# An eight-core graph network kernel: two row chunks interleaved over the first sixteen tiles, with the first tile loaded ahead of x

## The chip, the cores and the metric

The kernel runs on 8 cores of one Trainium2 chip, all with the same program on their own data, and the cores do not talk to each other. The metric is device time in microseconds of the slowest core.

## The reference

N is 4096, D is 128. Each core makes 512 of the 4096 output rows, but it needs the whole first stage for that, so every core computes the first stage for all rows, beginning with its own.

```
ax = a @ x ;  h = ax + (1 + eps) * ax ;  3 times: h = relu(h @ W[i].T + b[i])
x = x + concat(conv(layernorm(x), adj), conv(x2, adj)) @ Wm.T + bm      # first stage, two branches
x = x + ffn on the 2047 highest of 4096 rows of layernorm(x)            # router
x = x + where(adj < 1, exp(-(1/adj - 1)^2 / 0.5), 0) @ (layernorm(x) @ W + B)
x = x + mixture of 8 experts, 2 per row, on layernorm(x)
```

## The kernel before

The first stage is some 70% of the span and the part that the change touches. It multiplies adj (64 MB in f32) with two right sides, the normalized x (branch 0, "x1") and x2 (branch 1). To keep f32 accuracy each operand is split into a high part (f32r) and a low part (the rest), and a product is three matmuls: high by high, high by low, low by high (`split3`, L1212 to L1214).

The rows of adj are worked in NC = 8 chunks of 512. A chunk needs NU1 = 16 adj tiles of 128 x 1024 (512 KB), so there are 128 tiles, and the PE work of one of them is called a unit: 2 blocks x 2 branches x 3 matmuls = 12 matmuls of 512 columns. A chunk's sums stand in two PSUM banks (6 and 7 for even chunks, 0 and 1 for odd ones). Tile n of the sequence passes these steps, each in its engine's own in-order queue:

- SP issues the load into `raw[n % 4]` (L332) when the low part of tile n - 4 is made.
- ACT makes the high part `ahi[n % 4]` (`hi`, L559), when the tile has landed and unit n - 4 is done.
- DVE makes the low part `alo[n % 4]` (`lo`, L814).
- PE runs unit n (`main1`, `branch1`).

The right side is made in the shadow of chunk 0, in eight groups of 4 blocks. Unit p of chunk 0 needs group p // 2. x and x2 are loaded in five pieces XG, of 4, 4, 8, 8 and 8 blocks. For a piece of x DVE makes the statistics (`x_stats`, L820, L823), POOL the scale (`x_scale`, L415 to L419: rs_v, nmr, rs_y, nmr). For a group ACT makes x2's high part (L541), then normalizes x1 (L549, four instructions) and makes its high part (L552), and POOL makes both low parts (L424, L430). In ACT's queue, two high parts of tiles follow each group. In POOL's queue the order is scale of a piece, x2 low, x1 low of its groups. After the last group POOL splits the layers' weights (L443 to L455).

When a chunk c - 1 has its sums, three layers and a merge follow during chunk c. ACT copies the sums (`sums_high`, after the high part of tile 2 of the chunk), DVE makes their low part (`sums_low`, after tile 3), PE runs the layers after units 2, 5 and 8 (`LAYER_AT`; 3 matmuls for each branch) and the merge after unit 11 (`MERGED_AT`; 16 matmuls of 128 columns, L1257). ACT takes each layer out after tiles 6, 9 and 12, DVE makes the low parts after 7 and 10. Then DVE adds the residual and takes statistics (after tile 15), POOL computes the scale (`scale(c)`, L460), and DVE's norm, state, router and statistics follow at tiles 2, 8, 9 and 13 of the next chunk.

Beside this, in every chunk: three more adj tiles (`sens`) are loaded by SP at tiles 4, 5 and 6 and worked on by DVE and ACT; up to three of the experts' weight blocks are loaded (`stage`, at tiles 7, 8, 11), split by POOL (L484, L486) and stored again (L321, L322, at tiles 10, 12, 14, where SP waits for POOL's split). POOL's queue splits the blocks of a chunk and then runs `scale(c)`.

## Time and profile before

| | us |
|---|---|
| three runs | 586.19, 586.46, 601.64 |
| median | 586.46 |
| the profiled execution | 588.12 |
| spans of its cores | 579.1 to 586.4 |
| PE, DVE, ACT, POOL busy on core 1 | 553.1, 422.4, 349.8, 175.5 |

All the rows are of core 1, the slowest of the profiled execution, where they don't name another. Times count from the start of the span. A row of a timeline has the start, the duration, the engine, the line, the operation, its output and inputs, and in brackets how long the engine had been idle before and what ended that. Merged instructions have one row with a count (x2). A PE record is longer than the distance to the next one, since matmuls overlap; distances between starts are the price. SPq is the issuing of DMAs by SP; its duration is not that of the transfer.

### The profile page before, as it was taken

Reading aid. Unit: us, or ns where it says so; the run is one execution under the profiler, and the core shown is the slowest. Engines: PE = TensorE matmul, PEld = TensorE weight load, DVE = VectorE, ACT = ScalarE, POOL = GpSimd, SP = SyncE. Lnnn points to the kernel's source line nnn. Section 1 sums busy time; section 2 is a strip of 40 time slices with the busy share of each in tenths; the row PEclk is TensorE's granted clock in tenths of the full one; section 3 lists DMA queues with packets and bytes.
Section 4 is the critical chain, followed back from the end, with each engine's and each line's share of the span. In section 5 each row is a group of like instructions: output and inputs, shape, how many; then the busy total and the mean of one; then the engine's idle time right before and its main releaser. Section 6 shows DMA issues by size and latency. Waiting matters only on the chain.

```text
span 586.4 us, 7137 instructions; the slowest of 8 cores (579.1 to 586.4 us)
## 1 busy us (share of the span) xinstructions
PE 553.1 (94%) x2461; PEld 439.7 (75%) x2461; DVE 422.4 (72%) x803; ACT 349.8 (60%) x513; POOL 175.5 (30%) x170
## 2 busy tenths in 40 slices
PE   2698989999999999899999999999998999998997
PEld 2477868887888888688888888888764666887775
DVE  4474778669868866786896686565659688847886
ACT  4767476648658655665775654464254667646653
POOL 4777933104004000400300140030212322214683
PEclk9989999999999999799999999999999999998999
DMA  8985889998898989959887878573079402900000
GB/s 244 321 232 193 246 262 253 295 280 252 253 280 277 242 264 279 226 164 294 305 250 205 307 234 261 193 227 142 2 216 312 190 1 90 327 15 1 2 1 18
DMA packets 36868, 119.53 MB, mean 204 GB/s; under 512 B 3936, under 2 KB 4704, under 8 KB 36704
## 3 DMA queue, kind: packets, MB, share of 16 engines
q1 hardware_dynamic: 36832, 119.08, 66.5%
q8 instruction: 19, 0.31, 0.2%
q14 instruction: 17, 0.14, 0.1%
HBM read 102.03 MB, written 17.04 MB: 203 GB/s over the span
## 4 chain that ended last, share of the span: by engine, by line
PE 68%; DVE 14%; DMA 6%; ACT 5%; POOL 3%; issue 2%; SPq 1%; ACTq 0%; POOLq 0%; DVEq 0%
PE bank L1212 20%; PE bank L1213 19%; PE bank L1214 19%; DMA raw<-adj_tiles_dram 6%; DVE alo L814 3%; PE bank L1257 2%; ACT ahi L559 2%; PE bank L1290 2%; PE bank L1389 2%; ACT hT L549 2%; DVE XU L1090 1%; DVE mparts L901 1%; PE bank L1247 1%; DVE rs_t L785 1%; POOL rs_y L417 1%
## 5 line engine op out<-in xcount | busy, mean ns | idle before, releaser
L814 DVE TENSOR_TENSOR alo<-raw,ahi 128x1024 fp32r<-128x1024 f32 x128 | 169.9, 1332 | 109.1 <-ACT ahi L559 108.7
L1212 PE MATMUL bank<-ahi,xhi 128*128 128x512 f32 x512 | 204.9, 400 | 16.7 <-DVE alo L814 16.7
L559 ACT ACTIVATE ahi<-raw 128x1024 fp32r<-128x1024 f32 x128 | 134.8, 1057 | 134.6 <-PE bank L1214 98.2
L1213 PE MATMUL bank<-alo,xhi 128*128 128x512 f32 x512 | 202.1, 395 | 0.0
L1214 PE MATMUL bank<-ahi,xlo 128*128 128x512 f32 x512 | 201.3, 393 | 0.0
L1212 PEld LDWEIGHTS bank<-ahi,xhi 128*128 128x128 f32 x512 | 97.7, 191 | 39.8 <-DVE alo L814 18.3
L1214 PEld LDWEIGHTS bank<-ahi,xlo 128*128 128x128 f32 x512 | 97.7, 191 | 21.1
L1213 PEld LDWEIGHTS bank<-alo,xhi 128*128 128x128 f32 x512 | 97.7, 191 | 20.9 <-issue 0.7
L484 POOL TENSOR_TENSOR phi<-stage,cp 128x512 fp32r<-128x512 f32 x16 | 21.1, 1321 | 134.7 <-DMA stage<-moe_w_dram 134.7
L460 POOL TENSOR_SCALAR rs_v<-mv 128x4 f32<-128x4 f32 x7 | 3.4, 481 | 144.7 <-DVE mv L853 144.7
L531 POOL TENSOR_TENSOR hlo<-hfull,hhi 128x512 fp32r<-128x512 f32 (+1 forms) x24 | 31.5, 1340 | 16.1 <-ACT hhi L732 16.0
L486 POOL TENSOR_TENSOR plo<-stage,phi 128x512 fp32r<-128x512 f32 x16 | 29.5, 1846 | 1.3
L1389 PE MATMUL bank<-wt,VM 128*128 128x256 f32 x128 | 28.6, 380 | 1.1 <-ACT VM L692 1.0
L1290 PE MATMUL bank<-hT,wp 128*128 128x512 f32 x64 | 29.5, 599 | 0.0
L628 ACT ACTIVATE ms<-bank,wp 128x512 f32<-128x512 f32 x42 | 27.6, 673 | 1.9 <-PE bank L1214 1.9
L901 DVE TENSOR_TENSOR mparts<-ms,mparts 128x512 fp32r<-128x512 f32 x28 | 28.0, 1038 | 0.0
L1389 PEld LDWEIGHTS bank<-wt,VM 128*128 128x128 f32 x128 | 23.9, 190 | 5.1 <-issue 2.1
L467 POOL TENSOR_TENSOR zp<-zT,zp 128x512 fp32r<-128x512 f32 x8 | 10.4, 1297 | 46.3 <-ACT zp L586 46.3
L1212 PE MATMUL bank<-mparts,gparts 128*128 128x512 f32 x42 | 17.7, 422 | 5.8 <-DVE mparts L901 5.8
L595 ACT ACTIVATE hT<-bank,wp 128x512 f32<-128x512 f32 x32 | 19.9, 711 | 3.5 <-PE bank L1214 3.5
L831 DVE SCALAR_TENSOR_TENSOR sens<-sens 128x1024 f32<-128x1024 f32 x16 | 19.5, 1219 | 3.3 <-DMA sens<-adj_tiles_dram 3.3
L837 DVE SCALAR_TENSOR_TENSOR sens<-sens 128x1024 f32<-128x1024 f32 x16 | 20.6, 1286 | 0.0
(232 smaller groups left out, 809.0 us busy)
## 6 DMA issues: line engine op xcount, KB each, us to landing
raw<-adj_tiles_dram SPq DMA_DIRECT2D x128, 512.0 KB, 6.2
sens<-adj_tiles_dram SPq DMA_DIRECT2D x16, 512.0 KB, 9.1
sens_dram<-sens SPq DMA_DIRECT2D x16, 512.0 KB, 6.7
wt<-sens_dram SPq DMA_DIRECT2D x8, 1024.0 KB, 11.1
stage<-moe_w_dram SPq DMA_DIRECT2D x16, 256.0 KB, 10.1
parts_dram<-phi SPq DMA_DIRECT2D x16, 256.0 KB, 5.1
parts_dram<-plo SPq DMA_DIRECT2D x16, 256.0 KB, 6.5
w1hi<-parts_dram SPq DMA_DIRECT2D x4, 512.0 KB, 21.2
```

Of the source, the lines that this page charges most:

```text
L484: pool.tensor_tensor(hi, src, zero, ALU.add).then_inc(whi_ready, 1)
L486: pool.tensor_tensor(lo, src, hi.bitcast(f32), ALU.subtract).then_inc(wlo_ready, 1)
L531: pool.tensor_tensor(hlo[e % 2][:, k, h], hfull[e % 2][:, k, h], hhi[e % 2][:, k, h].bitcast(f32), ALU.subtract).then_inc(hlo_ready, 1)
L559: act.activation(ahi[n % R1][:, :], raw[n % A1][:, :], ACT.Copy).then_inc(hi_ready, 1)
L628: act.activation(ms[:, b, :], bank[2 + b][:, :], ACT.Relu, bias=wp[:, a:a + 1]).then_inc(m_ready, 1)
L814: dve.tensor_tensor(alo[n % R1][:, :], raw[n % A1][:, :], ahi[n % R1][:, :].bitcast(f32), ALU.subtract).then_inc(lo_ready, 1)
L901: dve.tensor_tensor(mlo[b], ms[:, b, :], mhi[b].bitcast(f32), ALU.subtract).then_inc(mlo_ready, 1)
L1212: pe.matmul(dst, whi, mhi, start=start, stop=False)
L1213: pe.matmul(dst, whi, mlo, start=False, stop=False)
L1214: return pe.matmul(dst, wlo, mhi, start=False, stop=stop)
L1290: pe.matmul(down_bank(f)[:, :], wp1[:, a:a + D], hidden(f)[:, k, :], start=k == 0, stop=k == HB - 1).then_inc(down_done, 1)
L1389: last = pe.matmul(bank[(2, 0)[h]][:, HALF[h]], VM[:, i * CT + t, :], wt[i][:, t, HALF[h]], start=i == 0 and t == 0, stop=i == NC - 1 and ...
```

## The change

The order in which tiles are used becomes a list, `ORDER`: the first sixteen places alternate between chunk 0 and chunk 1, tile pairs 0 to 7 of each, then come pairs 8 to 15 of chunk 0 (places 16 to 23), pairs 8 to 15 of chunk 1 (places 24 to 31), and then chunks 2 to 7 as before. So x group g is first needed at place 4g for g up to 3, and at 16, 18, 20, 22 for the others. Everything that was placed by chunk and tile is now placed by n: the layers of chunk 0 after units 26, 29 and 32, its merge after 35, those of chunk 1 at 37, 40, 43 and 46, from chunk 2 on as before. The work of DVE behind the merge moves along with it.

SP issues tile 0 first, then x2 piece 0, x piece 0, tiles 1 and 2, pieces 1 of both, and the later pieces behind tiles 3, 4, 7, 8, 11 and 12. ACT makes x2 high of group 0, then the high parts of tiles 0, 1 and 2, then x1 high of group 0; groups 1 to 5 stand ahead of tiles 3, 6, 9, 12 and 14, groups 6 and 7 ahead of tile 16. DVE takes the statistics of pieces 1 to 4 after the low parts of tiles 2, 4, 8 and 12 and scales the first layer's weights after tile 17. PE runs branch 1 of three units and then branch 0 of the three, where it did so with two. POOL's queue is not changed. Left out of the diff below are the removed lines of DVE's placing, and edits that only rename an argument.

```diff
@@ -57,8 +57,15 @@
-    LAYER_AT = (2, 5, 8)
-    MERGED_AT = {c: (11 if c < NC - 1 else 10) for c in range(1, NC)}
+    FRONT = NU1 // 2
+    ORDER = [(n % 2, n // 2) for n in range(2 * FRONT)] + [(c, p) for c in range(2) for p in range(FRONT, NU1)]
+    ORDER += [(c, p) for c in range(2, NC) for p in range(NU1)]
+    HEAD = 3
+    ENDS = {c + 1: ORDER.index((c, NU1 - 1)) + 1 for c in range(NC)}
+    BASE = {c: {1: ENDS[1], 2: ENDS[2] + 3}.get(c, NU1 * c) for c in range(1, NC)}
+    LAYERS = {BASE[c] + p: (c, i) for c in range(1, NC) for i, p in enumerate((2, 5, 8))}
+    MERGES = {BASE[c] + (11 if c < NC - 1 else 10): c for c in range(1, NC)}
+    assert ALL1 == len(ORDER)
@@ -321,32 +328,28 @@
-            load_x(0)
-            load_x2(0)
+            X_AT, X2_AT = {3: 2, 7: 3, 11: 4}, {4: 2, 8: 3, 12: 4}
-                    sp.dma_start(raw[n % A1][:, :], adj_tiles[n, :, :]).then_inc(adj_in[n % A1], 16)
-                    if n == 1:
+                    tile = ORDER[n][0] * NU1 + ORDER[n][1]
+                    sp.dma_start(raw[n % A1][:, :], adj_tiles[tile, :, :]).then_inc(adj_in[n % A1], 16)
+                    if n == 0:
+                        load_x2(0)
+                        load_x(0)
+                    if n == 2:
-                        load_x(2)
-                    if n == 3:
-                        load_x2(2)
-                    if n == 4:
-                        load_x(3)
-                    if n == 5:
-                        load_x2(3)
-                    if n == 6:
-                        load_x(4)
-                    if n == 7:
-                        load_x2(4)
-                    if n == 9:
+                    if n in X_AT:
+                        load_x(X_AT[n])
+                    if n in X2_AT:
+                        load_x2(X2_AT[n])
+                    if n == 13:
-                    if n == 10:
+                    if n == 14:
@@ -615,7 +617,7 @@
-                        act.wait_ge(unit_done, c * NU1)
+                        act.wait_ge(unit_done, ENDS[c])
@@ -630,17 +632,20 @@
-            LOG_AT, RECIPROCAL_AT, LAYER_OUT_AT = {5: 0, 7: 1, 8: 2}, {10: 0, 11: 1, 13: 2}, {6: 0, 9: 1, 12: 2}
+            LOG_AT, RECIPROCAL_AT = {5: 0, 7: 1, 8: 2}, {10: 0, 11: 1, 13: 2}
+            SUMS_HIGH_AT = {BASE[c] + 2: c for c in range(1, NC)}
+            LAYER_OUT_AT = {BASE[c] + p: (c, i) for c in range(1, NC) for i, p in enumerate((6, 9, 12))}
-                    hi(c, p)
+                    n = c * NU1 + p
+                    hi(n)
-                    if p == 2:
-                        sums_high(c)
-                    if p in LAYER_OUT_AT:
-                        layer_out(c, LAYER_OUT_AT[p])
+                    if n in LAYER_OUT_AT:
+                        layer_out(*LAYER_OUT_AT[n])
+                    if n in SUMS_HIGH_AT:
+                        sums_high(SUMS_HIGH_AT[n])
@@ -649,19 +654,21 @@
-            x2_high(0)
-            hi(0, 0)
-            hi(0, 1)
-            x1_high(0)
-            x2_high(1)
-            hi(0, 2)
-            x1_high(1)
-            hi(0, 3)
-            for g in range(2, NC):
+            def x_high(g):
-                hi(0, 2 * g)
-                hi(0, 2 * g + 1)
+            X_HIGH_AT = {3: 1, 6: 2, 9: 3, 12: 4, 14: 5}
+            x2_high(0)
+            for n in range(HEAD):
+                hi(n)
+            x1_high(0)
+            for n in range(HEAD, NU1):
+                if n in X_HIGH_AT:
+                    x_high(X_HIGH_AT[n])
+                hi(n)
+            for g in range(6, NC):
+                x_high(g)
@@ -900,36 +906,44 @@
+            MASK_AT, SQUARE_AT = {4: 0, 5: 1, 6: 2}, {11: 0, 12: 1, 14: 2}
+            SUMS_LOW_AT = {BASE[c] + 3: c for c in range(1, NC)}
+            LAYER_LOW_AT = {BASE[c] + p: (c, i) for c in range(1, NC) for i, p in ((1, 7), (2, 10))}
+            BIAS_AT = {**{BASE[c] + 12: c for c in range(1, NC)}, BASE[NC - 1] + 5: NC}
+            RESIDUAL_AT = {BASE[c] + (15 if c < NC - 1 else 13): c for c in range(1, NC)}
+            NORM_AT = {BASE[c] + 18: c for c in range(1, NC - 1)}
+            STATE_AT = {BASE[c] + 24: c for c in range(1, NC - 1)}
+            ROUTER_AT = {BASE[c] + 25: c for c in range(1, NC - 1)}
+            STATS_AT = {BASE[c] + 29: c for c in range(1, NC - 1)}
+                    n = c * NU1 + p
+                    lo(n)
+                    if n in NORM_AT:
+                        norm_of(NORM_AT[n])
+                    if n in STATE_AT:
+                        state(STATE_AT[n])
+                    if n in ROUTER_AT:
+                        router(ROUTER_AT[n], x3[:, :, :])
+                    if n in STATS_AT:
+                        stats_before(STATS_AT[n])
+                    if n in SUMS_LOW_AT:
+                        sums_low(SUMS_LOW_AT[n])
+                    if n in LAYER_LOW_AT:
+                        layer_low(*LAYER_LOW_AT[n])
+                    if n in BIAS_AT:
+                        with_bias(BIAS_AT[n])
+                    if n in RESIDUAL_AT:
+                        residual(RESIDUAL_AT[n])
+                        stats_of(RESIDUAL_AT[n])
+                    if n == NU1 + 1:
+                        scale_first_layer()
@@ -951,29 +965,22 @@
+            def scale_first_layer():
+            X_STATS_AT = {2: 1, 4: 2, 8: 3, 12: 4}
-            lo(0, 0)
-            lo(0, 1)
-            x_stats(1)
-            x_stats(2)
-            for p in range(2, 5):
-                lo(0, p)
-            x_stats(3)
-            lo(0, 5)
-            lo(0, 6)
-            x_stats(4)
-            for p in range(7, 13):
-                lo(0, p)
-            dve.wait_ge(rw_in, 16)
-            dve.tensor_scalar(scale12[:, :], R("eps"), 1.0, 1.0, ALU.add, ALU.add).then_inc(consts_v, 1)
-            dve.wait_ge(consts_v, 1)
-            dve.wait_ge(wp_in, 32)
-            for b in range(2):
-                dve.tensor_scalar(gnnw[b][0], gnnw[b][0], scale12[:, b:b + 1], None, ALU.mult).then_inc(w0_scaled, 1)
-            for p in range(13, NU1):
-                lo(0, p)
+            for n in range(NU1):
+                lo(n)
+                if n in X_STATS_AT:
+                    x_stats(X_STATS_AT[n])
@@ -1224,12 +1232,12 @@
-            def main1(c, p):
-                pe.wait_ge(lo_ready, c * NU1 + p + 1)
-                last = branch1(c, p, 1)
-                if p == NU1 - 1:
+            def main1(n):
+                pe.wait_ge(lo_ready, n + 1)
+                last = branch1(n, 1)
+                if ORDER[n][1] == NU1 - 1:
-                branch1(c, p, 0).then_inc(unit_done, 1)
+                branch1(n, 0).then_inc(unit_done, 1)
@@ -1299,34 +1307,32 @@
-            for p in range(2):
-                pe.wait_ge(lo_ready, p + 1)
-                branch1(0, p, 1)
-            for p in range(2):
-                branch1(0, p, 0).then_inc(unit_done, 1)
-            for p in range(2, NU1):
-                main1(0, p)
-            pe.wait_ge(wp_in, 32)
+            for n in range(HEAD):
+                pe.wait_ge(lo_ready, n + 1)
+                branch1(n, 1)
+            for n in range(HEAD):
+                branch1(n, 0).then_inc(unit_done, 1)
+            for n in range(HEAD, ALL1 - R1):
+                main1(n)
+                if n == NU1:
+                    pe.wait_ge(wp_in, 32)
+                    pe.wait_ge(consts, 4 + CT)
+                if n in LAYERS:
+                    layer(*LAYERS[n], 1)
+                    layer(*LAYERS[n], 0)
+                if n in MERGES:
+                    merge(MERGES[n], (1, 0)).then_inc(merge_done, 1)
-            pe.wait_ge(consts, 4 + CT)
-            for c in range(1, NC):
-                for p in range(NU1 if c < NC - 1 else NU1 - R1):
-                    main1(c, p)
-                    if p in LAYER_AT:
-                        layer(c, LAYER_AT.index(p), 1)
-                        layer(c, LAYER_AT.index(p), 0)
-                    if p == MERGED_AT[c]:
-                        merge(c, (1, 0)).then_inc(merge_done, 1)
-            for p in range(NU1 - R1, NU1):
-                pe.wait_ge(lo_ready, ALL1 - NU1 + p + 1)
-                last = branch1(NC - 1, p, 1)
+            for n in range(ALL1 - R1, ALL1):
+                pe.wait_ge(lo_ready, n + 1)
+                last = branch1(n, 1)
-            for p in range(NU1 - R1, NU1):
-                branch1(NC - 1, p, 0).then_inc(unit_done, 1)
-                if p < NU1 - 1:
-                    last_layer(p - NU1 + R1, 1)
+            for n in range(ALL1 - R1, ALL1):
+                branch1(n, 0).then_inc(unit_done, 1)
+                if n < ALL1 - 1:
+                    last_layer(n - ALL1 + R1, 1)

```

## Rows read from the trace of the kernel before

**Rows 1.** The page, busy time and share of each engine.
```profile
PE 553.1 (94%) x2461; PEld 439.7 (75%) x2461; DVE 422.4 (72%) x803; ACT 349.8 (60%) x513; POOL 175.5 (30%) x170
```

**Rows 2.** All cores: span and mean granted TensorE clock of two of them.
```profile
core 1: 586.4 us, clock 0.985
...
core 4: 581.3 us, clock 0.990
```

**Rows 3.** Chain of waits: start, us, what; merges after units 27, 91 and 107.
```profile
106.24 1.78 PE bank L1257 x16
...
312.04 1.78 PE bank L1257 x16
...
361.60 1.78 PE bank L1257 x16
```

**Rows 4.** Timeline of PE: first unit, warm-up's end, units 4 and 16, a layer.
```profile
10.37 0.80 PE L1212 MATMUL bank<-ahi,xhi 128*128 128x512 f32 x1 [10.37 <-DVE alo L814]
...
13.95 0.43 PE L1214 MATMUL bank<-ahi,xlo 128*128 128x512 f32 x1
...
28.55 0.80 PE L1212 MATMUL bank<-ahi,xhi 128*128 128x512 f32 x1 [3.99 <-DVE alo L814]
...
66.33 0.39 PE L1212 MATMUL bank<-ahi,xhi 128*128 128x512 f32 x1
...
137.60 0.50 PE L1212 MATMUL bank<-mparts,gparts 128*128 128x512 f32 x1 [0.94 <-DVE mparts L901]
```

**Rows 5.** Timeline of POOL: scales of pieces 0 and 2, x2 low, first weight split.
```profile
5.21 0.23 POOL L415 TENSOR_SCALAR rs_v<-mv 128x4 f32<-128x4 f32 x1 [2.15 <-DVE mv L823]
...
7.11 1.26 POOL L424 TENSOR_TENSOR xlo<-VM,xhi 128x512 fp32r<-128x512 f32 x1
...
20.18 1.11 POOL L415 TENSOR_SCALAR rs_v<-mv 128x8 f32<-128x8 f32 x1
...
23.44 0.21 POOL L419 TENSOR_TENSOR nmr<-nmr,rs_y 128x8 f32<-128x8 f32 x1
...
83.23 1.98 POOL L484 TENSOR_TENSOR phi<-stage,cp 128x512 fp32r<-128x512 f32 x1 [10.85 <-DMA stage<-moe_w_dram]
```

**Rows 6.** Timeline of ACT: high part of tile 0, x1 high, tile 27.
```profile
8.00 1.06 ACT L559 ACTIVATE ahi<-raw 128x1024 fp32r<-128x1024 f32 x1 [2.55 <-DMA raw<-adj_tiles_dram]
...
10.31 1.63 ACT L549 ACTIVATE hT<-XU,nmr,rs_y 128x128 f32<-128x128 f32 x4
11.98 0.63 ACT L552 ACTIVATE xhi<-hT 128x512 fp32r<-128x512 f32 x1
...
94.77 1.06 ACT L559 ACTIVATE ahi<-raw 128x1024 fp32r<-128x1024 f32 x1 [1.43 <-DMA raw<-adj_tiles_dram]
```

**Rows 7.** Timeline of DVE: statistics of pieces 0 and 3, low parts of tiles 3, 27.
```profile
3.83 0.87 DVE L820 BATCH_NORM_STATS2 bn<-XU 128x6 f32<-128x128 f32 x4 [2.87 <-DMA XU<-x_dram]
...
19.63 1.54 DVE L814 TENSOR_TENSOR alo<-raw,ahi 128x1024 fp32r<-128x1024 f32 x1 [1.21 <-ACT ahi L559]
...
28.42 1.63 DVE L820 BATCH_NORM_STATS2 bn<-XU 128x6 f32<-128x128 f32 x8
30.08 0.64 DVE L823 BATCH_NORM_AGGREGATE mv<-bn 128x2 f32<-128x6 f32 x8
...
95.86 1.71 DVE L814 TENSOR_TENSOR alo<-raw,ahi 128x1024 fp32r<-128x1024 f32 x1 [1.01 <-ACT ahi L559]
```

**Rows 8.** Timeline of SP's issues: tile 27, then tiles 43 and 44.
```profile
87.77 0.45 SPq L332 DMA_DIRECT2D raw<-adj_tiles_dram  x1
...
137.87 2.62 SPq L332 DMA_DIRECT2D raw<-adj_tiles_dram  x2
```

**Rows 9.** Stretches: busy us of each engine (instructions), PEclk, DMA share, GB/s.
```profile
29.00:44.00 15.00, 15.00 (x55) 11.83 (x55) 11.03 (x35) 10.41 (x20) 11.42 (x9) 0.82 0.85 231
44.00:58.00 14.00, 12.33 (x55) 9.85 (x54) 6.95 (x7) 10.55 (x18) 10.40 (x10) 1.00 0.60 203
...
88.00:103.00 15.00, 15.00 (x67) 12.32 (x67) 13.21 (x11) 9.98 (x13) 5.71 (x4) 1.00 1.01 253
```

39 lines of the change are left out of this document (11 added, 28 removed).

## The prediction, before the changed kernel was run
> **What bounds the kernel now.** I read the page first: PE is busy 94% of the span, DVE 72% [rows 1]. The rows of all cores come next: the page's core 1 spans 586.4 us, the next longest 581.3, so core 1 carries about 5 us of its own [rows 2]. The median of the runs, 586.46, lies 1.7 us under the profiled execution's 588.12 and beside core 1's span; I work out a difference on core 1's trace and take it off the median.
>
> The chain of waits gives the price of the work. Between two merges of the steady part lie 49.56 us [rows 3]: a merge of 1.78, 192 matmuls of 16 units and 18 of three layers. So a matmul costs (49.56 - 1.78) / 210 = 0.2275 us, a unit (12) 2.73, a layer of both branches (6) 1.37. The merge at 106.24 follows unit 27, so unit 27 started at 103.5. Ahead of it PE has 27 units and 3 layers, 77.8 us; from its first matmul at 10.37 that reaches 88.2, so 15.3 us are lost in the front. This is what the change can win; the work behind is PE-bound and shifts whole.
>
> PE's timeline shows the largest piece [rows 4]: a wait of 3.99 ahead of unit 4 at 28.55, and after it a low clock (mean 0.82 from 29 to 44 us, that is 0.18 x 15 = 2.7 us lost [rows 9]). It comes from a chain through three in-order queues: x statistics (DVE), scale (POOL), x1 high (ACT), and in ACT's queue the next tile's high part stands behind the x group [rows 5 to 7].
>
> **The change part by part.**
>
> *First tile ahead of x.* SP issues tile 0, x2 group 0, x group 0. The same three transfers had landed before the first high part at 8.00 [rows 6]; in the old order x was used at 3.83 [rows 7]. As x is now the last of the three, I take it at 8.0. From the use of x to the end of POOL's x2 low (7.11 + 1.26) it took 4.5 us [rows 5, 7]: first matmul at 12.5, where it was 10.37. That is the lower bound. But POOL's small operations now run while DVE makes the low parts of tiles 0 and 1. rs_v took 0.23 with DVE free (5.21) and 1.11 beside a low part (20.18) [rows 5]. Two such meetings add 1.8, so 14.3; three would give 15.2. I take 14.3: the start is 3.9 us later, and no work lies over it.
> The Trainium skill (SBUF — State Buffer, "SBUF: two separate sides") says that a VectorE operation with two SBUF inputs and a GpSimd operation take one shared port pair as an exclusive lock for the whole instruction. By that rule each small POOL operation issued behind a low part waits it out and the start is at 14.3; if both only shared the bandwidth it would be near 12.5. This case's row agrees with the lock: the slow rs_v ended at 21.29, the low part of 19.63 at 21.17 [rows 5, 7].
>
> *Head of three, alternation, an x group every third or fourth unit.* Branch 1 of units 0 to 2, then branch 0: 36 matmuls, 8.2 us, plus 1.5 for the cold start (nine matmuls in the 3.6 us from 10.37 to 13.95 [rows 4]): PE is through at 24.0, and through units 3 to 5, which need only x groups 0 and 1, at 32.2. ACT makes x group 2 ahead of the high part of tile 6. From nmr of group 0 at 13.0: x1 high 2.3 (15.3), POOL x1 low 1.3 and scale of group 1 1.9 (18.7 with their starts), x1 high 2.3 (21.0), high and low part of tile 3 (23.4), low part of tile 4 (24.6), statistics of 8 blocks 2.3 (26.9, as 28.42 to 30.72), scale of 8 blocks 3.5 (30.5, as 20.18 to 23.65), x1 high 2.3 (32.8), both parts of tile 6 2.4: 35.2 [rows 5 to 7]. So a wait of 3.0 us stands ahead of unit 6, in place of the 3.99 ahead of unit 4. Unit 6 started at 36.9 before (28.55 plus 24 matmuls, 5.5 us, and 2.7 for the low clock, within 0.2). Here 1.7 us are won. The wait probably lowers the clock again, at a cost between 0 and the 2.7 of before; I take 1.6. After that the x groups come at units 9, 12, 14 with one to three units of cover; groups 6 and 7 come back to back ahead of tile 16, about 17 us after the end of unit 9 (ACT 4.0, POOL 1.3 + 3.5 to 4.4, ACT 6.3, DVE 1.3) against six units, 16.4 us: 0 to 0.8 lost. Unit 16 starts at 35.2 + 27.3 + 1.6 + 0.5 = 64.6; before at 66.33 [rows 4].
>
> *Layers of chunk 0 moved to units 26, 29, 32, merge to 35.* The same matmuls, later; two layers and nothing else leave the stretch ahead of unit 27. But something is late next. PE would reach the first layer at 64.6 + 11 x 2.73 = 94.6. That layer needs the low sums, which DVE makes behind the low part of tile 27. SP issues tile 27 at 87.77, behind the stores of the first split weights, for which it waits for POOL; and POOL waits until 83.23 for the stage transfer, in a burst of raw, sens and stage transfers [rows 8, 5]. ACT waited for tile 27 until 94.77, and its low part ended at 97.57 [rows 6, 7]. The new kernel issues tiles 16 to 23 at nearly the same times (they follow the low parts of 12 to 19, which the x chain sets), so I leave 97.57 standing. Low sums 0.6 (98.2), then the layer: unit 27 starts at 99.6. Before it started at 103.5 with two layers more behind it: 103.5 - 2.7 - 99.6 = 1.2 us are won, not the 5 us of PE's own path. The wait of 3.6 us (98.2 - 94.6), part of which will stand ahead of units 22 to 25, may lower the clock once more: 0 to 1.6, I take 0.8.
>
> *Chunk 1's layers moved to 37, 40, 43, its merge to 46.* A wait of 0.94 ahead of the second layer of chunk 1 at 137.60 [rows 4] should go, as that layer comes two units later: 0.9 won (0 at the least). Against it: POOL's scale of the first chunk waits for the residual, now behind tile 39 instead of 31, and the weight split for which SP waits ahead of tile 43 is queued behind that scale. SP issued tile 43 at 137.87 [rows 8]; now it is about 141 to 144 (after the low part of tile 39 a residual and statistics of about 2, a scale of 1.4, a split of 3.6). Low parts stood 5 to 7 us ahead of PE, so 0 to 2.4 are lost; I take 0.3.
>
> *Moved DVE work* (norm, state, router, statistics of the first two chunks) puts about 5 us more on DVE in units 48 to 53. The lead of DVE over PE and its idle quarter hide it; without them it costs up to 3. The first-layer scaling behind unit 17 and the weight loads at 14 have until unit 26: nothing.
>
> Sum: 1.2 - 0.8 + 0.9 - 0.3 = 1.0 us won. 586.46 - 1.0 = **585.4 us**. From both sides: with the good bounds 1.2 + 0.9 = 2.1 and about 1 more for a start without meetings; with the bad ones 1.2 - 1.6 - 2.4 = -2.8. The forecast's own range is 583 to 589.
>
> **The rivals.**
> *The cap at tile 27 is soft.* If tiles 16 to 23 are issued earlier, the stage transfer lands earlier and PE's own path counts: 5 us, and 7 with the start at 12.5 and no low clock. For it: the DMA engines are busy only 60% between 44 and 58 us. Against: from 88 us they are at 101% [rows 9], and ACT waits for tiles. 579 to 582; chance 0.25.
> *Slower: the late start is not made up.* Place: the chain to unit 6. Price: each further small POOL operation that waits out a low part adds 0.9; there are twelve up to unit 6, of which I counted three. It decides from unit 6 at 36.9, two more meetings. With four more (3.6) and the whole 2.7 for the clock instead of 1.6 the sum turns from 1.0 won to 3.7 lost, as the low parts of 12 to 19 and with them the cap move too: 589 to 592. Chance 0.2.
> *Crowding in units 36 to 53* (SP behind POOL, DVE behind its moved work): if the lead is not there, each of two chunks loses 3 to 5: 592 to 598, chance 0.04, above that 0.01.
> *The change does nothing*: gains and losses cancel; this lies within the forecast's range.
>
> **How the numbers follow.** Forecast 0.5, soft cap 0.25, late start 0.2, crowding 0.05. The range 580 to 590 leaves out the crowding and the tails of the other two. All cases but the last one's end lie within 2% (574.7 to 598.2), about what a measurement of this kernel can tell from no change: faster 0.01, same 0.95, slower 0.04.
>
> **What would show it.** First matmul at 12.5 to 15.2; a wait of 2 to 4 us ahead of unit 6, which POOL's nmr ends through ACT; unit 16 near 64.6; a wait of 1 to 4 us ahead of the first layer (after unit 26), ended by DVE's low sums; SP issuing tile 27 near 87. The prediction is wrong if PE runs into unit 6 without a wait, if tile 27 is issued before 84 or if the first layer does not wait: then 5 us and more are won. It is wrong on the other side if x comes later than 8 us.

## The result, and the profile after it

| | before | after |
|---|---|---|
| median of the runs, us | 586.33 (586.08 to 601.64) | 594.03 (593.07 to 594.48) |
| ratio to before, 95% interval | 1 | 1.0122 [1.0101, 1.0142] |
| profiled execution, slowest core, us | 586.4 | 592.7 |
| median over the cores: unit 12 starts | 55.8 | 55.4 |
| median over the cores: unit 16 starts | 66.8 | 69.8 |
| median over the cores: unit 48 starts | 169.1 | 176.2 |
| median over the cores: unit 60 starts | 208.0 | 215.6 |
| median over the cores: the last twelve matmuls of the first stage start | 416.8 | 425.5 |

The kernel is 1.2% slower: 8.6 us above the forecast of 585.4, and outside its range of 580 to 590. Medians in us, here and below, are of all executions; the ratios and their intervals leave out the slow ones (a die at a lower granted clock, or more than 1.5% above the fastest), such as that of 601.64. Each row of the table has the same PE work ahead of it in both kernels (between units 19 and 46 that is not so, since the layers were moved). Up to unit 12 nothing is lost; 3.4 us are lost between units 12 and 16, and 4.1 more between 16 and 48.

All cores after (span and mean granted TensorE clock; compare [rows 2]):
```profile
core 0: 592.7 us, clock 0.986
...
core 2: 592.4 us, clock 0.986
...
core 5: 592.3 us, clock 0.983
...
core 7: 581.2 us, clock 0.991
```
The chain of waits after, merges behind units 59, 91 and 107 (compare [rows 3]):
```profile
218.15 1.78 PE bank L1265 x16
...
318.35 1.78 PE bank L1265 x16
...
367.91 1.78 PE bank L1265 x16
```
From unit 91 to 107 the chain takes 49.56 us in both kernels, and both merges come 6.31 us later than before, as the span does (592.7 - 586.4 = 6.3). The loss lies in the front. PE's timeline of core 0 shows it as waits:
```profile
14.59 0.77 PE L1219 MATMUL bank<-ahi,xhi 128*128 128x512 f32 x1 [14.59 <-POOL xlo L427]
...
36.21 0.50 PE L1219 MATMUL bank<-ahi,xhi 128*128 128x512 f32 x1 [2.63 <-DVE alo L820]
...
63.59 0.50 PE L1219 MATMUL bank<-ahi,xhi 128*128 128x512 f32 x1 [0.99 <-DVE alo L820]
...
70.28 0.50 PE L1219 MATMUL bank<-ahi,xhi 128*128 128x512 f32 x1 [3.68 <-DVE alo L820]
...
102.62 0.47 PE L1219 MATMUL bank<-mparts,gparts 128*128 128x512 f32 x1 [0.51 <-DVE mparts L902]
...
114.11 0.50 PE L1219 MATMUL bank<-mparts,gparts 128*128 128x512 f32 x1 [1.70 <-DVE mparts L907]
...
163.83 0.79 PE L1219 MATMUL bank<-mparts,gparts 128*128 128x512 f32 x1 [3.13 <-DVE mparts L907]
```
In order: the first matmul, unit 6, unit 15, unit 16, and three waits ahead of layers: the first layer of chunk 0 (after unit 26), its second (after unit 29), the third of chunk 1 (after unit 43). The stretches, columns as in [rows 9]:
```profile
29.00:44.00 15.00, 12.37 (x48) 9.74 (x47) 9.34 (x21) 9.84 (x16) 9.43 (x9) 0.89 0.84 211
44.00:58.00 14.00, 14.00 (x64) 11.58 (x63) 6.21 (x20) 9.64 (x16) 7.78 (x7) 1.00 0.99 252
58.00:73.00 15.00, 10.32 (x41) 7.79 (x40) 6.89 (x5) 10.24 (x17) 12.94 (x11) 0.93 0.49 177
...
155.00:170.00 15.00, 11.87 (x41) 9.21 (x40) 10.88 (x11) 11.45 (x14) 0.00 (x0) 0.77 0.91 258
```
PE is full from 44 to 58 us and then idles a third of the next 15 us, while GpSimd has the busiest of the shown stretches there (12.94 us) and the DMA engines are at 0.49. The stretch from 155 has the lowest clock (0.77).

**The chain to unit 16.** ScalarE, core 0: high parts of tiles 13 and 15, then x groups 6 and 7, then tile 16.
```profile
53.08 1.06 ACT L561 ACTIVATE ahi<-raw 128x1024 fp32r<-128x1024 f32 x1 [3.23 <-DMA raw<-adj_tiles_dram]
...
54.57 1.64 ACT L552 ACTIVATE hT<-XU,nmr,rs_y 128x128 f32<-128x128 f32 x4
...
61.21 1.06 ACT L561 ACTIVATE ahi<-raw 128x1024 fp32r<-128x1024 f32 x1 [3.21 <-DMA raw<-adj_tiles_dram]
62.18 0.61 ACT L544 ACTIVATE xhi<-VM 128x512 fp32r<-128x512 f32 x1
62.70 1.64 ACT L552 ACTIVATE hT<-XU,nmr,rs_y 128x128 f32<-128x128 f32 x4
...
67.63 3.88 ACT L561 ACTIVATE ahi<-raw 128x1024 fp32r<-128x1024 f32 x4
```
GpSimd: x1 low of group 5, the first and the last operation of the last piece's scale; then the scale of chunk 0's residual and the next weight split.
```profile
57.01 1.31 POOL L433 TENSOR_TENSOR xlo<-hT,xhi 128x512 fp32r<-128x512 f32 x1 [0.44 <-ACT xhi L555]
58.40 1.11 POOL L418 TENSOR_SCALAR rs_v<-mv 128x8 f32<-128x8 f32 x1
...
61.66 0.20 POOL L422 TENSOR_TENSOR nmr<-nmr,rs_y 128x8 f32<-128x8 f32 x1
...
140.50 1.14 POOL L463 TENSOR_SCALAR rs_v<-mv 128x4 f32<-128x4 f32 x1 [37.49 <-DVE mv L859]
...
142.73 1.04 POOL L487 TENSOR_TENSOR phi<-stage,cp 128x512 fp32r<-128x512 f32 x1
```
Two releases meet at 62 us: tile 15 lands (61.21), and the last scale ends (61.86). The scale is queued behind group 5's low part, that behind ScalarE's group 5, and that behind the high part of tile 13, which waited 3.23 us for its transfer. From 62.18 two whole x groups run ahead of tile 16's high part at 67.63.

Core 0 is not every core. Tile 13 was waited for 1.9 to 3.4 us on cores 0, 2, 5 and 6, and 0.4 us or less on the other four; tile 15 for 1.2 us on core 1 and 2.7 to 4.8 us on the other seven. ScalarE of core 3, tiles 14 and 15:
```profile
55.05 1.06 ACT L561 ACTIVATE ahi<-raw 128x1024 fp32r<-128x1024 f32 x1 [1.21 <-DMA raw<-adj_tiles_dram]
60.45 1.06 ACT L561 ACTIVATE ahi<-raw 128x1024 fp32r<-128x1024 f32 x1 [4.34 <-DMA raw<-adj_tiles_dram]
```

The sync engine's issues (tile 15, held behind the weight loads; tile 27; tile 31; tile 43), and VectorE around the second layer of chunk 0 (low parts of tile 31, then those of the layer):
```profile
46.51 17.38 SPq L339 DMA_DIRECT2D raw<-adj_tiles_dram  x5
...
91.94 0.46 SPq L339 DMA_DIRECT2D raw<-adj_tiles_dram  x1
...
103.89 0.45 SPq L339 DMA_DIRECT2D raw<-adj_tiles_dram  x1
...
146.89 0.95 SPq L339 DMA_DIRECT2D raw<-adj_tiles_dram  x2
```
```profile
112.23 1.23 DVE L820 TENSOR_TENSOR alo<-raw,ahi 128x1024 fp32r<-128x1024 f32 x1 [2.11 <-ACT ahi L561]
113.37 1.29 DVE L907 TENSOR_TENSOR mparts<-ms,mparts 128x512 fp32r<-128x512 f32 x2
```

### The profile page after: what moved, and what is told of

It reads as the page before. It is cut to its first block, busy times and chain, and to the rows that moved or that the text cites. A ratio compares the mean times of both kernels' runs of the same rounds, so it can differ in the third digit from the quotient of the medians.

```text
span 592.7 us, 7135 instructions; the slowest of 8 cores (581.2 to 592.7 us)
## 1 busy us (share of the span) xinstructions
PE 553.3 (93%) x2461; PEld 440.6 (74%) x2461; DVE 419.1 (71%) x803; ACT 349.2 (59%) x513; POOL 176.8 (30%) x170
## 4 chain that ended last, share of the span: by engine, by line
PE 55%; DVE 17%; DMA 16%; ACT 5%; POOL 4%; issue 3%; SPq 1%; ACTq 0%; POOLq 0%; DVEq 0%
PE bank L1219 16%; PE bank L1221 15%; PE bank L1220 15%; DMA raw<-adj_tiles_dram 12%; DVE alo L820 3%; PE bank L1265 2%; ACT ahi L561 2%; DMA stage<-moe_w_dram 2%; PE bank L1298 2%; PE bank L1395 2%; DVE XU L1097 1%; ACT hT L552 1%; POOL plo L489 1%; DMA sens_dram<-sens 1%; PE bank L1255 1%
## 5 line engine op out<-in xcount | busy, mean ns | idle before, releaser
L561 ACT ACTIVATE ahi<-raw 128x1024 fp32r<-128x1024 f32 x128 | 135.0, 1058 | 143.4 <-PE bank L1221 84.7
L1219 PEld LDWEIGHTS bank<-ahi,xhi 128*128 128x128 f32 x512 | 98.0, 191 | 44.2 <-issue 15.3
L907 DVE TENSOR_TENSOR mparts<-ms,mparts 128x512 fp32r<-128x512 f32 x28 | 24.9, 931 | 0.0
```

Source lines behind the costliest of these rows:

```text
L561: act.activation(ahi[n % R1][:, :], raw[n % A1][:, :], ACT.Copy).then_inc(hi_ready, 1)
L907: dve.tensor_tensor(mlo[b], ms[:, b, :], mhi[b].bitcast(f32), ALU.subtract).then_inc(mlo_ready, 1)
L1219: pe.matmul(dst, whi, mhi, start=start, stop=False)
```

## The experiments

Six theories were tried, in five rounds. A: the weight loads, now ahead of tile 15, delay it. B: GpSimd's scale of chunk 0 stands ahead of the weight splits, so that the sync engine issues tile 43 late. C: the late x loads share the DMA engines with the tiles. D: the order of the x work on the three engines sets unit 16. E and F concern the second layer of chunk 0: E, that a store of split weights holds back tile 31; F, that the layer's low parts stand behind tile 31's. (The recorded expectation of `weights_at_16` calls theory A "Theory F".) Comparisons across rounds go by the ratios, since not all rounds ran on the same chip. Unit starts are medians over the eight cores of one execution. The changed kernel, scale_behind_split, store_at_34 and low_sooner have the same program up to unit 16 and start it at 69.8, 68.8, 69.8 and 69.2, so such a median can be read to about 1 us.

**Weight loads (A) and scale (B).** The edits of `weights_at_10` and of `scale_behind_split`; `both_moves` has both, `before_weights_at_14` is the kernel before with the loads at 13 and 14.
```diff
-                    if n == 13:      # row pack
-                    if n == 14:      # weight pack
+                    if n == 9:
+                    if n == 10:
```
```diff
                 for i in PARTS[c]:
                     split_weights(i)
-                scale(c)
+                if c == 2:
+                    scale(1)
+                if c != 1:
+                    scale(c)
```


> The changed kernel with the loads of the rows and of the weight pack (1.2 MB) back behind tiles 9 and 10, where they stood before the change, instead of 13 and 14. Theory A (this load holds up tile 15, which took 14.7 us to land and cost PE 0.99 + 3.68 us of waits ahead of units 15 and 16, and about 1.6 us of low clock): 588 to 590 us, unit 16 near 66 instead of 70.3, no wait over 1 us ahead of units 15 and 16. Rival (the late start and the wait ahead of unit 6 set it; ACT's x groups 6 and 7 stand ahead of tile 16 in either case): 593 to 594 us, unit 16 still near 70.

> The changed kernel with POOL's scale of the first chunk behind the two weight splits of the next one, not ahead of them. Theory B (SP waits for the split that stands behind the scale, issues tile 43 at 146.9 instead of 137.9, and cores with the least lead lose 3 us of waiting and 1.6 to 3.2 of low clock near 160 us): tile 43 issued near 139 to 142, no wait of 3 us near 160, 589 to 591 us for the slowest core. Rival (the slowest cores owe their time to the front alone, the late tile 43 is covered): 593 to 594 us.

> The two edits together. If A and B are independent causes that make up the loss: 584 to 587 us, at or under the kernel before, as the late start is made up by the alternation. If the late start is the cause: 591 to 594 us.

> The kernel before the change with only this part of the change: rows and weight pack loaded behind tiles 13 and 14. Theory A (a 1.2 MB load ahead of tile 15 holds that tile up whatever the order of chunks): 2 to 5 us slower than before, 588 to 591 us. Rival (harmless in itself, it hurts only where x groups 6 and 7 stand behind tile 15 in ACT's queue): 586 to 587 us.

| kernel | us | ratio to before | unit 16 | unit 36 | unit 60 |
|---|---|---|---|---|---|
| changed kernel | 594.03 | 1.0122 [1.0101, 1.0142] | 69.8 | 135.8 | 215.6 |
| weights_at_10 | 596.09 | 1.0143 [1.0072, 1.0213] | 72.0 | 136.2 | 213.8 |
| scale_behind_split | 591.53 | 1.0091 [1.0061, 1.0121] | 68.8 | 134.6 | 213.1 |
| both_moves | 595.64 | 1.0140 [1.0086, 1.0195] | 72.4 | 137.6 | 216.3 |
| before_weights_at_14 | 588.50 | 1.0034 [1.0008, 1.0059] | 68.2 | | 210.0 |

In weights_at_10 the loads are out of tile 15's way, but ScalarE now waits for tile 11 (3.8 us in the median over the cores), and unit 16 came 2 us later, not sooner: the wait only moved. The cleaner test of A is weights_at_16 below. B holds for its own wait: the sync engine's issues in scale_behind_split (core 6), a store of split weights and then tile 43, are
```profile
140.97 0.33 SPq L328 DMA_DIRECT2D parts_dram<-phi  x1
141.34 0.43 SPq L329 DMA_DIRECT2D parts_dram<-plo  x1
141.82 1.57 SPq L339 DMA_DIRECT2D raw<-adj_tiles_dram  x2
```
Over the cores the median of tile 43's issue is 139.7 instead of 146.8, and no core waits near 160 us, where two waited 2.9 and 3.1. The ratios differ by 0.0031, or 1.8 us, but the two intervals overlap. both_moves, at 595.64, lies in neither of its two expected ranges. In the old order the late weight loads cost something too (1.0034).

**Loads sooner (C), the x order (D), x first.** `loads_at_6` issues everything that is no tile by position 6; `loads_at_6_scale` adds B's edit, `x_chain_ahead` adds D's order to both. `x_first` is the changed kernel with x loaded ahead of tile 0.
```diff
-            X_AT, X2_AT = {3: 2, 7: 3, 11: 4}, {4: 2, 8: 3, 12: 4}
+            X_AT, X2_AT = {3: 2, 5: 3, 6: 4}, {4: 2, 5: 3, 6: 4}
...
-                    if n == 13:
-                    if n == 14:
+                    if n == 6:
+                    if n == 6:
```
The order of D (the comments name the engines and are not in the code):
```diff
-            X_STATS_AT = {2: 1, 4: 2, 8: 3, 12: 4}            # VectorE
+            X_STATS_AT = {2: (1, 2), 5: (3,), 8: (4,)}
-            for i, groups in enumerate(((0,), (1,), (2, 3), (4, 5), (6, 7))):   # GpSimd
-                x_scale(i)
-                for g in groups:
-                    x2_low(g)
-                    x1_low(g)
+            for g in range(NC):
+                if g in (0, 1, 2, 4):
+                    x_scale(XG_OF[g])
+                if g == 5:
+                    x_scale(4)
+                x2_low(g)
+                x1_low(g)
-            X_HIGH_AT = {3: 1, 6: 2, 9: 3, 12: 4, 14: 5}      # ScalarE
+            X_HIGH_AT = {3: 1, 6: 2, 9: 3, 11: 4, 13: 5, 15: 6}
...
-            for g in range(6, NC):
-                x_high(g)
+            x_high(7)
```


> The changed kernel with the late pieces of x and x2 issued behind tiles 5 and 6 and the rows and weight pack behind tile 6 (in place of tiles 7 to 14), so that they go out before SP stands waiting for the low part of tile 3. Theory C (3.3 MB that SP holds back until 24 us share the queue with tiles 12 to 15 and delay them, so the x groups 6 and 7 begin late): unit 16 near 66 to 67 instead of 70 on most cores, 588 to 591 us. Rival D (the wait ahead of unit 16 is the chain of POOL's last scale and two x groups in a row, whatever lands when): unit 16 at 69 to 70 still, 592 to 595.

> The same with POOL's scale of the first chunk behind the two weight splits, which alone brought the median from 594 to 591.5. Theory C and B together: 585 to 588. If only B counts: 590 to 592.

> The kernel of loads_at_6_scale with the x chain drawn ahead: DVE takes the statistics of piece 2 right behind those of piece 1, of piece 3 behind tile 5, of piece 4 behind tile 8; POOL's scale of piece 4 stands ahead of group 5's low parts; ACT makes groups 4, 5, 6 ahead of tiles 11, 13, 15. Theory D: the wait ahead of unit 6 (2.3 to 3.3) goes or falls under 1, that ahead of unit 16 falls under 1 and the two stretches of low clock go: unit 16 at 62 to 64, 580 to 584 us. Rival (a wait moved is only moved: tiles of units 20 to 30 cap the gain): unit 16 near 63, but 586 to 590, with a longer wait of 3 us or more near 113.

> The changed kernel with x and x2 piece 0 issued ahead of tile 0 as before the change, nothing else. If the late start matters: first matmul near 11 to 12 instead of 15, unit 6 at 34 to 35, 589 to 592 us. Rival (the chain behind unit 6 and the DMA queue set unit 16): first matmul 4 us earlier, unit 16 the same within 1 us, 593 to 595.

| kernel | us | ratio to before | first matmul | unit 6 | unit 16 | unit 36 |
|---|---|---|---|---|---|---|
| loads_at_6 | 593.58 | 1.0124 [1.0076, 1.0173] | 15.2 | 36.4 | 71.6 | 137.2 |
| loads_at_6_scale | 595.30 | 1.0143 [1.0081, 1.0204] | 14.5 | 35.9 | 71.2 | 137.8 |
| x_chain_ahead | 593.21 | 1.0138 [1.0087, 1.0189] | 15.3 | 33.8 | 68.7 | 136.6 |
| x_first | 591.89 | 1.0089 [1.0062, 1.0117] | 10.7 | 34.9 | 67.6 | 134.8 |

C falls: early loads do not bring unit 16 forward (71.6). In loads_at_6 no core waits for tiles 12 to 16 any more, but ScalarE waits 1.4 to 4.0 us for tile 7 instead, and PE still waits 3.8 to 4.6 us ahead of unit 16. The order of D with these loads brought unit 6 forward by 3 us (33.8; the changed kernel has 37.1), and a new wait of 2.8 to 7.0 us ahead of unit 7 took it back, so x_chain_ahead decided nothing; its 593.21 is far from the 580 to 584 expected of D. The wait is for tile 7, which all the early loads stand ahead of (ScalarE, core 1):
```profile
39.56 1.06 ACT L566 ACTIVATE ahi<-raw 128x1024 fp32r<-128x1024 f32 x1 [7.10 <-DMA raw<-adj_tiles_dram]
```
x first starts PE 5 us sooner, of which 2.2 are left at unit 16 (0.9 in x_first_store_at_34 below, which is the same up to there); the time is 1.0089, with an interval that overlaps that of the changed kernel.

**The store ahead of tile 31 (E), and the moves together.** `store_at_34` is scale_behind_split with the store of split block 2 behind tile 34; `weights_at_16` adds the loads of row and weight pack behind tile 16; `x_first_store_at_34` adds x first to store_at_34; `all_moves` has all three, the order of D, and its x loads spread:
```diff
-                    if c and p in PARTS_OUT_AT and PARTS_OUT_AT[p] < len(PARTS[c]):
+                    if c and n != 30 and p in PARTS_OUT_AT and PARTS_OUT_AT[p] < len(PARTS[c]):
                         store_parts(PARTS[c][PARTS_OUT_AT[p]])
+                    if n == 34:
+                        store_parts(2)
```
```diff
-            X_AT, X2_AT = {3: 2, 7: 3, 11: 4}, {4: 2, 8: 3, 12: 4}
+            X_AT, X2_AT = {3: 2, 6: 3, 8: 4}, {4: 2, 6: 3, 8: 4}
```


> The kernel of scale_behind_split (changed kernel, POOL's scale of the first chunk behind two splits) with the store of weight block 2 issued by SP behind tile 34 instead of 30. In every kernel of the changed order seen so far PE waits 2 to 4 us near 113 for the second layer of chunk 0, whose low sums DVE makes behind tile 31. Theory E (SP holds tile 31 back until POOL has split block 2, and since the layers were moved to 26, 29, 32 this tile sets the layer): tile 31 issued 3 to 5 us earlier, no wait over 1 us near 113, no low clock there, unit 36 at 130 to 132 instead of 134.6, 587 to 589 us. Rival (tile 31 is late because the DMA queue is full): the wait stays within 1 us, 591 to 593.

> The same with the rows and the weight pack (1.2 MB) behind tile 16 instead of 13 and 14, where raw tiles are not in a hurry. Theory F (the weight pack ahead of tile 15 makes ACT wait 3 us for that tile, and all of ACT's chain to tile 16 follows): unit 15 without a wait, unit 16 at 66 to 67 instead of 69 to 70, 2 us faster than store_at_34. Rival D (POOL's last scale, behind group 5, sets unit 16): unit 16 within 1 us of store_at_34, same time.

> The kernel of store_at_34 with x and x2 piece 0 ahead of tile 0 again. x_first alone gave 591.9 against 594.0 and unit 16 at 67.6 instead of 69.8. If the parts add: unit 36 near 129 to 131, 585 to 587 us. If not: as store_at_34.

> The kernel of x_first_store_at_34, with the weight pack behind tile 16 and the x chain drawn ahead (statistics of piece 2 behind those of piece 1, of 3 behind tile 5, of 4 behind tile 8; POOL's scale of piece 4 ahead of group 5; ACT's groups 4, 5, 6 ahead of tiles 11, 13, 15), with pieces 3 and 4 of x behind tiles 6 and 8 and not in one burst. If the causes named are all: no wait over 1.5 us between 35 and 160 us, unit 16 near 62 to 63, unit 36 near 125 to 128, 580 to 583 us, faster than the kernel before. Rival (the DMA queue caps tiles 20 to 35, as they are issued): unit 16 near 63, unit 36 at 129 to 131 all the same, 585 to 588.

| kernel | us | ratio to before | unit 16 | unit 36 | unit 60 |
|---|---|---|---|---|---|
| store_at_34 | 595.19 | 1.0100 [1.0073, 1.0128] | 69.8 | 137.2 | 215.7 |
| weights_at_16 | 592.26 | 1.0068 [1.0043, 1.0093] | 69.6 | 134.8 | 212.9 |
| x_first_store_at_34 | 593.19 | 1.0072 [1.0045, 1.0099] | 69.0 | 135.4 | 213.1 |
| all_moves | 585.24 | 0.9934 [0.9908, 0.9960] | 60.2 | 126.8 | 205.6 |

E falls: the sync engine issues tile 31 only 1.8 us sooner (100.7 instead of 102.4 in the medians over the cores, where 3 to 5 were expected), and the wait at the second layer stays 0.6 to 4.0 us. A falls here for unit 16: with the weight loads behind it, weights_at_16 starts it at 69.6, as store_at_34 does. Units 36 and 60 come 2.4 and 2.8 us sooner there, which no theory explains and no run separates. all_moves is the first kernel faster than the one before, by 0.7%; its time misses the 580 to 583 that were expected if the named causes were all. It changes too much at once to name a cause, which the next round was for.

**The x chain alone, all but the chain, and the layer's low parts (F).** `x_chain_alone` is the changed kernel with D's order and the spread x loads, `all_but_chain` is all_moves without these two. `low_sooner` is scale_behind_split, and `all_moves_low_sooner` is all_moves, with
```diff
-            LAYER_LOW_AT = {BASE[c] + p: (c, i) for c in range(1, NC) for i, p in ((1, 7), (2, 10))}
+            LAYER_LOW_AT = {BASE[c] + p: (c, i) for c in range(1, NC) for i, p in ((1, 7 - (c == 1)), (2, 10 - (c == 1)))}
```


> The changed kernel, with the x chain of all_moves alone: x loads at positions 3, 6 and 8, statistics of pieces 1 and 2 together, GpSimd's last scale ahead of group 5's low parts, high parts of groups 4 to 7 at 11, 13, 15 and 16. Theory D (the chain of x work set unit 16): unit 16 starts at 63 to 67 us instead of 69.8 and the time is 589 to 592. Rival (the later start and the weight loads ahead of tile 15 set it): unit 16 stays at 69 to 70 and the time at 593 to 595.

> all_moves with the x chain put back as in the changed kernel: x ahead of tile 0, weight loads at position 16, GpSimd's scale of chunk 0's layer behind its splits, store of block 2 at 34. Theory D: unit 16 is back at 67 to 69 us, and the time at 590 to 593. Rival: unit 16 stays below 63 and the time at 585 to 587.

> scale_behind_split, with the low parts of the second and third layer of chunk 0 one unit sooner on VectorE (behind the low split of unit 30 and 33, not 31 and 34). Theory F (PE's wait near 113 us stands behind tile 31's split, which stands ahead of the layer's low parts): the wait falls from 0.6 to 4 us to under 1 us, unit 36 starts 1 to 2 us sooner than 134.6 and the time is 589.5 to 591. Rival (the tiles themselves land late, so PE waits for unit 30 or 31 instead): the wait only changes its place, unit 36 at 134 to 135.5 and the time 591 to 592.5.

> all_moves with the same step of the layer's low parts. Theory F: the wait of 1.7 to 4.4 us at 102 to 109 us falls below 1 us, unit 36 starts at 124 to 125.5 instead of 126.8 and the time is 583 to 584.5. Rival: unit 36 stays at 126 to 127.5 and the time at 585 to 586.

| kernel | us | ratio to before | unit 6 | unit 16 | unit 36 | unit 48 | unit 60 |
|---|---|---|---|---|---|---|---|
| x_chain_alone | 585.72 | 0.9968 [0.9945, 0.9992] | 33.8 | 61.6 | 128.7 | 168.1 | 206.8 |
| all_but_chain | 591.73 | 1.0078 [1.0059, 1.0097] | 35.2 | 67.4 | 134.4 | 173.6 | 212.4 |
| low_sooner | 590.79 | 1.0053 [1.0035, 1.0071] | 36.7 | 69.2 | 132.9 | 172.7 | 212.0 |
| all_moves_low_sooner | 583.82 | 0.9931 [0.9913, 0.9949] | 33.4 | 60.8 | 124.3 | 166.3 | 205.3 |

D holds once the loads are spread as well, and by more than was expected of it: the two together bring unit 16 forward by 8.2 us and the ratio from 1.0122 to 0.9968, with intervals far apart. Of the 8.2 us, 3.3 are there at unit 6 already (33.8 instead of 37.1), 5.3 at unit 12 (50.1 instead of 55.4), and 2.9 come between units 12 and 16. All the rest without these two leaves unit 16 at 67.4. ScalarE and GpSimd of x_chain_alone, core 6:
```profile
53.04 0.63 ACT L557 ACTIVATE xhi<-hT 128x512 fp32r<-128x512 f32 x1
56.42 1.06 ACT L563 ACTIVATE ahi<-raw 128x1024 fp32r<-128x1024 f32 x1 [2.75 <-DMA raw<-adj_tiles_dram]
57.38 0.62 ACT L546 ACTIVATE xhi<-VM 128x512 fp32r<-128x512 f32 x1
```
```profile
45.94 1.11 POOL L418 TENSOR_SCALAR rs_v<-mv 128x8 f32<-128x8 f32 x1
...
49.99 0.20 POOL L422 TENSOR_TENSOR nmr<-nmr,rs_y 128x8 f32<-128x8 f32 x1
```
The last scale ends at 50.19 instead of 61.86. Group 6 (ends 53.67) is done before tile 15 lands, so tile 15's landing at 56.42 releases one x group, not two.

PE in low_sooner, core 2, the second layer of chunk 0 and that of chunk 1 (after units 29 and 40):
```profile
111.15 0.39 PE L1222 MATMUL bank<-mparts,gparts 128*128 128x512 f32 x1
...
150.74 0.50 PE L1222 MATMUL bank<-mparts,gparts 128*128 128x512 f32 x1 [3.47 <-DVE mparts L910]
```
F holds for its wait: no core of low_sooner waits ahead of the second layer of chunk 0, where those of the changed kernel waited 0.6 to 3.9 us. Unit 36 is 1.7 us sooner than in scale_behind_split (expected 1 to 2). But five cores now wait 0.6 to 3.5 us at 145 to 151 us, in front of chunk 1's second layer, and units 36 to 60 take 79.1 us against 78.5: part is given back. In all_moves the same edit moved unit 36 from 126.8 to 124.3 and unit 60 only from 205.6 to 205.3; PE of the slowest core of all_moves_low_sooner waits ahead of the first and the second layer of chunk 1:
```profile
131.07 0.50 PE L1225 MATMUL bank<-mparts,gparts 128*128 128x512 f32 x1 [0.41 <-DVE mparts L907]
...
143.88 0.50 PE L1225 MATMUL bank<-mparts,gparts 128*128 128x512 f32 x1 [2.99 <-DVE mparts L912]
```
and the ratio stayed (0.9934, 0.9931).

**The two halves of the chain.** `x_loads_alone` has only the spread x loads, `x_order_alone` only D's order.

> The changed kernel, with the x loads of pieces 3 and 4 at tile positions 6 and 8 instead of 7, 8, 11 and 12, and nothing else. If the loads set unit 16: it starts at 62 to 65 us instead of 69.8 and the time is 586 to 589. If the order on the engines set it: unit 16 stays at 68 to 70.5 and the time is 592 to 594.

> The changed kernel, with the order of the x work of x_chain_alone on ScalarE, VectorE and GpSimd, and the x loads where the change has them. VectorE would stand at the statistics of piece 4, behind unit 8's low split, until the load issued behind tile 11 has landed, and this load stands behind a wait of the sync engine for unit 7's split. If the loads set unit 16: a new wait of 2 us or more at units 9 to 12, unit 16 at 66 to 71 and the time 589 to 594. If the order set it: unit 16 at 61 to 64 and the time 585 to 588.

| kernel | us | ratio to before | unit 6 | unit 12 | unit 16 | unit 36 |
|---|---|---|---|---|---|---|
| x_loads_alone | 591.78 | 1.0113 [1.0071, 1.0155] | 36.8 | 54.8 | 67.6 | 133.9 |
| x_order_alone | 590.02 | 1.0111 [1.0061, 1.0161] | 35.6 | 56.2 | 68.1 | 131.1 |

Neither half alone does it: 2.2 and 1.7 us at unit 16, together 8.2, and in the time neither shows (1.0113 and 1.0111). x_loads_alone lies between its two cases; x_order_alone came much as its first case had it, with a new wait of 1.7 to 4.5 us ahead of unit 9. The loads set where the chain to unit 16 starts: in x_loads_alone no core waits for tile 13, its high part starts at 49.9 in the median instead of 52.5, but from there to the end of tile 16's low part it still takes 17.1 to 18.2 us over the cores. The order sets how long that is, as one x group fewer stands in between: in x_chain_alone it takes 11.6 to 13.8 us. In x_loads_alone ScalarE (core 6) still waits for GpSimd's scale ahead of two groups in a row:
```profile
58.37 1.06 ACT L561 ACTIVATE ahi<-raw 128x1024 fp32r<-128x1024 f32 x1 [2.63 <-DMA raw<-adj_tiles_dram]
59.33 0.61 ACT L544 ACTIVATE xhi<-VM 128x512 fp32r<-128x512 f32 x1
60.78 1.65 ACT L552 ACTIVATE hT<-XU,nmr,rs_y 128x128 f32<-128x128 f32 x4 [0.83 <-POOL nmr L422]
```
In x_order_alone VectorE (core 7) stands at the statistics of the last piece, whose load comes too late for the new order, and PE waits for the low part behind them (4.20 us at 48.89):
```profile
45.40 1.65 DVE L827 BATCH_NORM_STATS2 bn<-XU 128x6 f32<-128x128 f32 x8 [4.75 <-DMA XU<-x_dram]
```

## Why the prediction was wrong, by its own steps

*First matmul 14.3.* The number is right on core 0 (14.59), partly by luck: x came 0.85 us later than the 8.0 assumed, and one small operation of the first scale, not two, was held up by a low part. VectorE's first statistics and its low part of tile 0, and GpSimd's rs_v:
```profile
8.85 0.87 DVE L826 BATCH_NORM_STATS2 bn<-XU 128x6 f32<-128x128 f32 x4 [7.89 <-DMA XU<-x_dram]
...
10.05 1.19 DVE L820 TENSOR_TENSOR alo<-raw,ahi 128x1024 fp32r<-128x1024 f32 x1
```
```profile
10.22 1.11 POOL L418 TENSOR_SCALAR rs_v<-mv 128x4 f32<-128x4 f32 x1 [7.16 <-DVE mv L829]
```
The rs_v ended at 11.33 and the low part beside it at 11.24. This agrees with the port lock of the Trainium skill (SBUF — State Buffer, "SBUF: two separate sides"). Over the cores x was used at 7.57 to 9.45, later than 8 on six of them, which the prediction had named as a sign of being wrong; the median of the first matmul, 15.8, lies 0.6 above the upper bound of 15.2.

*Unit 6 at 35.2 behind a wait of 3.0.* Nearly on core 0: 36.21 behind 2.63, with the low clock (0.89 in 29 to 44, a loss of 0.11 x 15 = 1.6 us) as taken. In the median over the cores it is 37.1, 1.9 us late and past the 36.9 from which the rival of the late start was to decide. That rival is right about this place; x_first shows that it is not most of the loss, as the 5 us of start are worth 0.9 to 2.2 at unit 16.

*"Groups 6 and 7 come back to back ahead of tile 16 ...: 0 to 0.8 lost. Unit 16 starts at 64.6."* This step failed; unit 16 started at 70.28 (69.8 as the median), 5.7 us later. On core 0 the length of the chain was right: from the start of tile 13's high part (53.08) to the end of tile 16's low part (70.2) it took 17.1 us, the sum had 17. Its start was wrong. The sum let ScalarE begin when PE was through with unit 9, by its own numbers at 47.7. PE was through at 48.8, 1.1 us later, which came down from unit 6. ScalarE then ended tile 12's high part at 49.85 and waited 3.23 us, since tile 13 had not landed. That landing was in no term of the sum. The transfer was issued at 42.89, while the last x load (37.69 and 39.92) was under way and right ahead of the row and weight loads, and took 10.2 us. The DMA engines, which the kernel before had at 0.60 in 44 to 58 us [rows 9], were at 0.99 there: the change had moved loads into this stretch, and their bytes were in no term either. On cores 3, 4 and 7 ScalarE hardly waited for tile 13, but 4.3 to 4.8 us for tile 15, and the chain took 18.1 to 19.6 us instead of 17. The experiments show that the place of the x loads and the order of the x work both have to change to take the 5 us back (unit 16 at 61.6, of which 3.3 us are won at unit 6 already), while moving the weight loads alone does not. Which transfer delayed which tile stays open.

The wait ahead of unit 16 has a low clock behind it that the sum did not have at this place (0.83 in 70 to 80 us, 0.17 x 10 = 1.7 us):
```profile
70.00:80.00 10.00, 9.72 (x36) 7.84 (x37) 9.16 (x9) 3.14 (x4) 9.56 (x9) 0.83 0.71 221
```

*"The weight loads at 14 have until unit 26: nothing."* Right for their user and for unit 16 (69.6 without them ahead of it), but not nothing in the time: behind tile 16 they gained 2.9 us in the median (595.19 to 592.26, intervals overlapping), and in the old order they cost 0.34%, interval 0.08 to 0.59%.

*"I leave 97.57 standing ...: unit 27 starts at 99.6."* Wrong, as a result of the last step: tile 27 was issued at 91.94 instead of 87.77 (91.2 instead of 86.9 in the medians over the cores), because tiles 16 to 23 follow the low parts of 12 to 19, which the x chain had delayed. The premise that the x chain of both kernels sets these at the same times was the error. Unit 27 started at 104.1, and PE, itself late, waited only 0.51 ahead of the first layer, not 3.6. That the low sums end this wait was right.

*What was not in the sum: the second layer of chunk 0.* The first layer ends at 104.1, and three units, 8.2 us, stand until the second. Its output is made on ScalarE behind the high part of tile 30 and ends at 110.2, then a reciprocal part and the high part of tile 31 run, VectorE's low part of tile 31 (112.23), and only then the layer's own (113.37): PE waited 1.70 here, 0.6 to 3.9 over the cores, 2.4 in the median. By size alone, this wait and the low clock behind unit 16 (1.7 us) come to the 4.1 us lost between the medians of units 16 and 48. low_sooner takes the wait away by putting the layer's low parts ahead of tile 31's.

*Tile 43 "about 141 to 144", 0.3 lost.* The mechanism was right (a split queued behind a scale that waits for the residual behind tile 39), the size was not: on the slowest core it was issued at 146.89, as everything ahead of it was late, and the third layer of chunk 1 waited 3.13 us and then ran at a low clock, which 155 to 170 shows at 0.77, that is 3.4 us more.

Cores without this wait show its weight: six cores took 77.4 to 78.8 us from unit 36 to unit 60, cores 1 and 0 took 82.4 and 84.7.

Core 0 by the prediction's prices: from unit 27 to unit 60 there are 33 units, 8 layers and 3 merges, 90.1 + 10.9 + 5.3 = 106.3 us. It took 219.7 - 104.1 = 115.6. The 9.3 us between are the waits 1.70 + 0.57 + 3.13, of which the second, 0.57, stands ahead of the second layer of chunk 1, and the clock, 3.4; 0.5 stays open. The forecast had 1.1 of losses in there (0.8 for the clock, 0.3 for tile 43), so on this core 4.5 us of the miss lie ahead of unit 27 and 8.2 behind it: unit 60 came at 219.7, where the sum led to 208.1 - 1.0 = 207.1. Of these 12.6 us, 5.3 do not show in the time: the 5 us that core 1 carried of its own before, and that the sum left standing, lay between unit 60 and the last twelve matmuls (422.8 - 208.1 = 214.7 us, where the median core took 208.8); core 0 took 209.4 there after. That leaves 7.3, and the other 1.3 of the 8.6 is the distance of the runs' median, 594.03, from this core's span. The 0.94 to be won at 137.60 came to 0.4 (0.94 - 0.57).

*The cases.* By its time, 594.03 lies in the range of the crowding rival (592 to 598, chance 0.04), not in that of the late start (589 to 592). By its mechanism it is none of the cases alone: the late start reached its point at unit 6, tiles were short between units 12 and 16, the second layer of chunk 0 waited, and the crowding of the sync engine behind GpSimd cost time on cores 0 and 1 (waits of 3.13 and 2.92 us near 164). Cores 2 and 5 span 592.4 and 592.3 us without it. The chance of 0.25 for a soft cap was misplaced in sign: the cap is soft (it moved 4.2 us with the low parts of 12 to 19), and it moved the wrong way. all_moves shows it the other way round: tile 27 issued at 81.2 and unit 27 at 91.9 on core 0.
